# Loading the cross stage's first inputs during attention, and spreading a batch's output sums ahead of the mixing of the batch before

## The diff under test

The first inputs of the cross block (its weights, the bias, the first context, the output projection's weights, the output sums of batches 0 and 1, the tokens of batch 0) are loaded by SyncE late in attention's list of steps, and GpSimd makes the spreading matrix `id_r` there, where ScalarE made it in the cross block. They lie in an arena of 72 KB per partition, over attention's inputs and projection weights, which are used for the last time before. The third block's buffers lie in the same arena. In the list of the cross block, batch 0's `o_proj` goes behind the energies of batch 1, and `o_t` of batch b + 1 goes ahead of `mix` of batch b. The tokens of batch 1 have a buffer of their own from the start, since `wo_t` no longer passes through it.

```diff
+class Ahead:
+    def __init__(self, nc, ctx, arena):
...
+        self.c_raw = arena.at("c_raw", [P, CC, T], F32, 0)
+        self.wx_raw = arena.at("wx_raw", [P, 2, CC, DX], F32, 4 * KB)
+        self.on_sb = [arena.at(f"on_sb{i}", [P, KC, T], F32, (8 + 8 * i) * KB) for i in range(2)]
+        self.x_sb = [arena.at(f"x_sb{i}", [P, TILES, D], F32, (24 + 8 * i) * KB) for i in range(2)]
+        self.wo_raw = arena.at("wo_raw", [P, KC, D], F32, 40 * KB)
+        self.id_r = arena.at("id_r", [P, B * KC, DK, HEADS // KC], F32R, 64 * KB)
...
+def load_outputs(sp, ahead, o_dram, b):
+
+    for k in range(KC):
+        heads = o_dram[b, k * HEADS // KC:(k + 1) * HEADS // KC]
+        sp.dma_start(ahead.on_sb[b % 2][:, k], heads[:, 0:DK].rearrange("h d t -> d h t")).then_inc(ahead.on_in[b % 2], 16)
...
     at += [(8 * PER_BATCH * b - 33.0, "load_x", b) for b in range(1, B)]
+    at += [(104.0 + 2 * n, "ahead", n) for n in range(6)] + [(119.0, "ahead_id", 0)]
...
+            def load_ahead(n):
+
+                if n == 0:
+                    wait_full(sp, ("proj_v", ROUNDS - 2, TILES - 1))
+                    wait_full(sp, ("proj_k", ROUNDS - 1, 2))
+                    for i in range(2):
+                        sp.wait_ge(filled[i], 16 * PIECES * KC // 2)
+                    sp.dma_start(ahead.wx_raw[:, 0], late["wxq_t"].rearrange("(k p) n -> p k n", p=P)).then_inc(ahead.wx_in, 16)
+                    sp.dma_start(ahead.wx_raw[:, 1], late["wxk_t"].rearrange("(k p) n -> p k n", p=P)).then_inc(ahead.wx_in, 16)
+                    sp.dma_start(ahead.bias[:, 0:1], late["bxq"]).then_inc(ahead.wx_in, 16)
+                    sp.dma_start(ahead.bias[:, 1:2], late["bxk"]).then_inc(ahead.wx_in, 16)
+                if n == 1:
+                    sp.dma_start(ahead.c_raw[:], late["ctx_t"][0].rearrange("(k p) t -> p k t", p=P)).then_inc(ahead.c_in, 16)
+                if n == 2:
+                    sp.dma_start(ahead.wo_raw[:], late["wo_t"].rearrange("(k p) n -> p k n", p=P)).then_inc(ahead.wo_in, 16)
+                if n == 3:
+                    load_outputs(sp, ahead, o_dram, 0)
+                if n == 4:
+                    sp.dma_start(ahead.x_sb[0][:], late["x"][0].rearrange("(i p) f -> p i f", p=P)).then_inc(ahead.x_in[0], 16)
+                if n == 5:
+                    load_outputs(sp, ahead, o_dram, 1)
...
+                if kind == "ahead_id":
+                    wait_full(pool, ("proj_v", ROUNDS - 2, TILES - 1))
+                    wait_full(pool, ("proj_k", ROUNDS - 1, 2))
+                    pool.tensor_copy(ahead.id_r[:], c.id_f[:].rearrange("p (g h) -> p g h", g=B * KC).unsqueeze(2)
+                                     .broadcast_to([P, B * KC, DK, HEADS // KC])).then_inc(ahead.id_done, 1)
...
-    plan = energies(0) + turned("o_t", 0) + rows("o_proj", 0) + turned("a_t", 0) + energies(1)
+    plan = energies(0) + turned("o_t", 0) + turned("a_t", 0) + energies(1) + rows("o_proj", 0)
     for b in range(B):
-        plan += turned("x1_t", b) + rows("mix", b)
+        plan += turned("x1_t", b)
+        plan += turned("o_t", b + 1) if b + 1 < B else []
+        plan += rows("mix", b)
         if b == B - 1:
             plan += last_part(b - 1)
         else:
-            plan += turned("a_t", b + 1) + turned("o_t", b + 1) + rows("o_proj", b + 1)
+            plan += turned("a_t", b + 1) + rows("o_proj", b + 1)
         plan += turned("x2_t", b) + [("logit", b)] + energies(b + 2)
...
             sp.dma_start(den[:], o_dram[:, :, DK].rearrange("b h t -> (b h) t")).then_inc(den_in, 16)
-            sp.dma_start(wx_raw[:, 0], wxq_t.rearrange("(k p) n -> p k n", p=P)).then_inc(wx_in, 16)
-            sp.dma_start(wx_raw[:, 1], wxk_t.rearrange("(k p) n -> p k n", p=P)).then_inc(wx_in, 16)
-            sp.dma_start(bias[:, 0:1], bxq).then_inc(wx_in, 16)
-            sp.dma_start(bias[:, 1:2], bxk).then_inc(wx_in, 16)
-            sp.dma_start(c_raw[:], ctx_t[0].rearrange("(k p) t -> p k t", p=P)).then_inc(c_in, 16)
-
-            load_o(0)
-            sp.dma_start(x_sb[:, 1], wo_t.rearrange("(k p) n -> p k n", p=P)).then_inc(wo_in, 16)
-            sp.dma_start(x_sb[:, 0], x[0].rearrange("(i p) f -> p i f", p=P)).then_inc(x_in[0], 16)
+            sp.dma_start(x_sb[1][:], x[1].rearrange("(i p) f -> p i f", p=P)).then_inc(x_in[1], 16)
             sp.dma_start(g_raw[:, :, 0:E], gate_t.rearrange("(k p) e -> p k e", p=P)).then_inc(g_in, 16)
...
-            act.activation(id_r[:], c.id_f[:].rearrange("p (g h) -> p g h", g=B * KC).unsqueeze(2)
-                           .broadcast_to([P, B * KC, DK, HEADS // KC]), ACT.Copy).then_inc(w_hi_done, 1)
```

More of the change, by code:

```diff
@@ L9 @@
+import math
 from contextlib import ExitStack
@@ L55, with __init__, at @@
 MROWS = ROWS + 3
+KB = 1024
+class Arena:
+    def __init__(self, nc, ctx):
+        self.nc, self.base = nc, nc.sbuf_base
+        ctx.enter_context(nc.sbuf_tensor("arena", [P, 72 * KB // 4], F32))
+    def at(self, name, shape, dt, offset):
+        return self.nc.alloc_sbuf_tensor_at(name, shape, dt, offset=self.base + offset)
+class Ahead:
+    def __init__(self, nc, ctx, arena):
+        sem = lambda name: ctx.enter_context(nc.semaphore(name))
+        self.c_raw = arena.at("c_raw", [P, CC, T], F32, 0)
[4 more added lines that the diff above has]
+        self.id_r = arena.at("id_r", [P, B * KC, DK, HEADS // KC], F32R, 64 * KB)
+        self.bias = ctx.enter_context(nc.sbuf_tensor("bias_x", [P, 2], F32))
+        self.wx_in, self.c_in, self.wo_in, self.id_done = sem("wx_in"), sem("c_in"), sem("wo_in"), sem("id_done")
+        self.x_in = [sem(f"x_in{i}") for i in range(2)]
+        self.on_in = [sem(f"on_in{i}") for i in range(2)]
 class Common:
@@ L124, in later, with attention @@
     return [step for *_, step in sorted(out)]
-def attention(nc, c, x_t, wq_t, wk_t, wv_t, parts_dram, o_dram, idx_row, idx_col, atoms, eaw, imp_t, w_t, s_dram):
+def attention(nc, c, arena, ahead, late, x_t, wq_t, wk_t, wv_t, parts_dram, o_dram, idx_row, idx_col, atoms, eaw, imp_t, w_t, s_dram):
     plan, times = attention_plan()
@@ L144, in attention @@
         sem = lambda name: ctx.enter_context(nc.semaphore(name))
[L146 to L150, removed]
+        x_raw = arena.at("x_raw", [P, KC, T], F32, 0)
+        x_hi = arena.at("x_hi", [P, KC, T], F32R, 8 * KB)
+        x_lo = arena.at("x_lo", [P, KC, T], F32R, 16 * KB)
+        w_hi = arena.at("w_hi", [P, 3, KC, D], F32R, 24 * KB)
+        w_lo = arena.at("w_lo", [P, 3, KC, D], F32R, 48 * KB)
         q_st = sb("q_st", [P, STACKS, HR, T], BF16)
@@ L285, in _ @@
                     load_stacks(r)
+                if kind == "ahead":
+                    if r == 3:
+                        for i in range(2):
+                            sp.wait_ge(o_stored[i], 16 * GROUPS * PER_BATCH * 2 // 2)
+                    load_ahead(r)
                 if kind == "fill":
@@ L677, in cross_plan, with cross @@
     return plan
-def cross(nc, c, x, o_dram, ctx_t, wxq_t, wxk_t, bxq, bxk, wo_t, gate_t, x2_dram, logits, g):
+def cross(nc, c, arena, ahead, x, o_dram, ctx_t, gate_t, x2_dram, logits, g):
     plan = cross_plan()
@@ L692, in cross @@
         sem = lambda name: ctx.enter_context(nc.semaphore(name))
-        wo_hi, wo_lo = sb("wo_hi", [P, KC, D], F32R), sb("wo_lo", [P, KC, D], F32R)
-        wx_raw = sb("wx_raw", [P, 2, CC, DX], F32)
+        wo_hi, wo_lo = arena.at("wo_hi", [P, KC, D], F32R, 48 * KB), arena.at("wo_lo", [P, KC, D], F32R, 56 * KB)
+        wx_raw, wo_raw, c_raw, bias, id_r, x_sb, on_sb = (
+            ahead.wx_raw, ahead.wo_raw, ahead.c_raw, ahead.bias, ahead.id_r, ahead.x_sb, ahead.on_sb)
         wx_hi, wx_lo = sb("wx_hi", [P, 2, CC, DX], F32R), sb("wx_lo", [P, 2, CC, DX], F32R)
-        g_raw = sb("g_raw", [P, KC, P], F32)
+        g_raw = arena.at("g_raw", [P, KC, P], F32, 6 * KB)
         g_hi, g_lo = sb("g_hi", [P, KC, P], F32R), sb("g_lo", [P, KC, P], F32R)
-        bias = sb("bias_x", [P, 2], F32)
-        x_sb = sb("x_sb", [P, 2, TILES, D], F32)
-        on_sb = sb("on_sb", [P, 2, KC, T], F32)
         den, den_hi, den_lo = sb("den", [P, T], F32), sb("den_hi", [P, T], F32R), sb("den_lo", [P, T], F32R)
-        id_r = sb("id_r", [P, B * KC, DK, HEADS // KC], F32R)
         t_hi, t_lo = sb("t_hi", [P, 2, KC, T], F32R), sb("t_lo", [P, 2, KC, T], F32R)
-        c_raw = sb("c_raw", [P, CC, T], F32)
         c_hi, c_lo = sb("c_hi", [P, CC, T], F32R), sb("c_lo", [P, CC, T], F32R)
@@ L715, in cross @@
         ps = [ctx.enter_context(nc.psum_tensor(f"ps_c{i}", [P, T], F32)) for i in range(8)]
-        wo_in, wx_in, g_in = sem("wo_in"), sem("wx_in"), sem("g_in")
+        g_in = sem("g_in")
+        wo_in, wx_in, c_in, x_in, on_in = ahead.wo_in, ahead.wx_in, ahead.c_in, ahead.x_in, ahead.on_in
         w_hi_done, w_lo_done = sem("cw_hi_done"), sem("cw_lo_done")
@@ L720, in cross @@
         free = [sem(f"c_free{i}") for i in range(8)]
-        x_in = [sem(f"x_in{i}") for i in range(2)]
```

(61 more changed lines are left out.)

## The computation

```python
x = _layernorm(x + _L0_attn_ref(x, L0_attn_Wq, L0_attn_Wk, L0_attn_Wv, L0_attn_Wo), axis=-1)
x = _layernorm(x + _L0_xattn_ref(x, ctx_1024, L0_xattn_Wq, L0_xattn_bq, L0_xattn_Wk, L0_xattn_bk), axis=-1)
x = _layernorm(x + _L0_ffn_ref(x, ...), axis=-1)
...
# end of _L0_attn_ref
        probs = jax.nn.softmax(scores, axis=-1)
        out = jnp.einsum('bhnrc,bhncd->bhnrd', probs, vw)
        out = out.reshape(B, H, T, dk).transpose(0, 2, 1, 3).reshape(B, T, D)
        return out @ Wo.T
...
# _L0_xattn_ref
    query = jnp.einsum('bnc,dc->bnd', teacher_features, Wq) + bq
    key = jnp.einsum('bnc,dc->bnd', teacher_features, Wk) + bk
    energy = jnp.einsum('bnd,bmd->bnm', query, key)
    attention = jax.nn.softmax(energy, axis=-1)
    x_m = jnp.einsum('bln,bmn->blm', teacher_logits, attention)
    return x_m
```

## Baseline

| what | value |
|---|---|
| time, median of 3 runs | 951.8 us (948.45 to 954.38) |
| the profiled execution: its time, its span | 955.63 us, 953.9 us |
| TensorE granted clock over the span | 0.872 of full speed |
| TensorE matmul busy | 709.7 us, 74% |
| VectorE busy | 550.5 us, 58% |
| ScalarE busy | 338.5 us, 35% |
| GpSimd busy | 188.5 us, 20% |
| DMA moved | 125.58 MB, mean 132 GB/s |
| first load of the cross block issued | at 458.95 us |
| last matmuls of the cross block | at 701.04 us |

### Profiler output for the unedited kernel

The page is one execution under the profiler, slowest core; times in us unless marked ns, Lnnn a source line. Parts: engine busy times, 40 slices in busy tenths (PEclk is TensorE's granted clock), DMA queues, the critical chain, the costliest instruction groups (busy, mean ns, idle before and its releaser), DMA issues. The chain is left out here.

```text
span 953.9 us, 14123 instructions
## 1 busy us (share of the span) xinstructions
PE 709.7 (74%) x4773; PEld 537.3 (56%) x4773; DVE 550.5 (58%) x1829; ACT 338.5 (35%) x591; POOL 188.5 (20%) x184
## 2 busy tenths in 40 slices
PE   5679998899998999989367787887731299999300
PEld 4556666666676666755145576665621278888200
DVE  5477667666566666652367667666659922222265
ACT  4115444433434334447324122221145423333113
POOL 2001200011012333320101010100102332231384
PEclk9799999989998989989777899898965589999755
DMA  7876868456686556551722130201044355555476
GB/s 224 166 155 122 229 169 210 114 154 177 169 206 125 119 110 124 107 84 47 230 78 67 56 99 1 85 5 44 1 155 154 104 161 168 163 166 144 131 229 212
DMA packets 65480, 125.58 MB, mean 132 GB/s; under 512 B 14531, under 2 KB 29635, under 8 KB 62339
## 3 DMA queue, kind: packets, MB, share of 16 engines
q1 hardware_dynamic: 52819, 105.54, 40.5%
q0 software_dynamic: 10288, 18.75, 8.4%
q10 hardware_dynamic: 2304, 0.40, 0.3%
HBM read 75.93 MB, written 48.23 MB: 130 GB/s over the span
## 5 line engine op out<-in xcount | busy, mean ns | idle before, releaser
L473 DVE CUSTOM_DVE_ANT_0 masked<-ps_s,mask 128x256 bf16<-128x256 f32 (+1 forms) x512 | 173.5, 385 | 121.7 <-PE ps_s L584 121.2
L409 ACT ACTIVATE probs<-ps_e 128x512 f32<-128x512 f32 (+1 forms) x256 | 125.3, 543 | 139.9 <-PE ps_e L610 128.2
L584 PE MATMUL ps_s<-k_st,q_st 96*128 96x256 bf16 (+1 forms) x512 | 91.9, 277 | 24.2 <-DVE n_max L473 15.3
L603 PE MATMUL ps_e<-q_st,k_st 99*128 99x256 bf16 (+1 forms) x512 | 95.0, 268 | 5.1 <-DMA q_st<-m_part 4.7
L1299 DVE TENSOR_TENSOR l_lo<-ps_x,l_hi 128x512 fp32r<-128x512 f32 x39 | 27.0, 692 | 98.3 <-ACT l_hi L1200 98.3
L349 POOL DMA_INDIRECT s_dram<-e_value,e_index x32 | 50.6, 1582 | 117.0 <-DMA s_dram<-e_value,e_index 106.7
L603 PEld LDWEIGHTS ps_e<-q_st,k_st 99*128 99x128 bf16 x512 | 48.5, 101 | 33.9 <-issue 8.5
L584 PEld LDWEIGHTS ps_s<-k_st,q_st 96*128 96x128 bf16 x512 | 34.0, 102 | 54.2 <-DVE n_max L473 23.8
L646 PE MATMUL ps_o<-probs,v_sb 128*17 128x256 f32 (+1 forms) x1024 | 56.8, 364 | 0.7 <-ACT probs L409 0.7
L1165 POOL DMA_INDIRECT xg<-x_dram,pair_token x39 | 38.9, 997 | 90.1 <-PE ps_x L1351 75.8
L1188 ACT ACTIVATE s_raw<-ps_x 128x512 f32<-128x512 f32 x39 | 23.3, 597 | 84.1 <-PE ps_x L1366 84.1
(11 more groups left out here) (229 smaller groups left out, 1479.7 us busy)
## 6 DMA issues: line engine op xcount, KB each, us to landing
parts_dram<-parts SPq DMA_DIRECT2D x32, 384.0 KB, 2.6
y_dram<-s_raw SPq DMA_DIRECT2D x39, 256.0 KB, 2.0
s_dram<-x_raw SPq DMA_DIRECT2D x16, 512.0 KB, 3.8
o_dram<-o_sb SPq DMA_DIRECT2D x32, 256.0 KB, 4.1
s_raw<-s_dram SPq DMA_DIRECT2D x16, 512.0 KB, 4.1
k_st<-parts_dram SPq DMA_DIRECT2D x16, 384.0 KB, 6.4
q_st<-parts_dram SPq DMA_DIRECT2D x16, 384.0 KB, 7.9
x_raw<-in_x_t SPq DMA_DIRECT2D x4, 1024.0 KB, 11.7
```

The lines of the kernel that those rows point to most:

```text
L409: act.activation(probs[:, head % SLOTS, c0:c1], ps_e[e % 3][:, 0:c1 - c0], ACT.Exp).then_inc(exp_done, 1)
L473: last = dve.tensor_tensor_reduce(out=masked[:, s % 2, n * width:(n + 1) * width], in0=ps_s[s % 2][:, n * width:(n + 1) * width], in1=mask ...
L584: mm = pe.matmul(ps[:, n * width:(n + 1) * width], q_st[0:ROWS, r % STACKS, h, i * P:(i + 1) * P], k_st[0:ROWS, r % STACKS, h, (i + 1) * P ...
L603: mm = pe.matmul(ps_e[e % 3][:, c0:c0 + width], k_st[0:MROWS, r % STACKS, h, j * P:(j + 1) * P], q_st[0:MROWS, r % STACKS, h, j * P:j * P ...
```

## Forecast, written ahead of the run

The prediction took the cross stage to hold the path alone, between attention's barrier and the experts. Savings of 8 + 32 + 3 make 43 us, loads may cost attention 1 us: 910 us, between 900 and 924.

## Measured

Run time went down by 4.0%.

The kernel now takes 911.63 us (median of 4 runs, 908.39 to 918.29), against 950.36 us for the kernel before (4 runs). The ratio is 0.9596, with a 95% interval of 0.9532 to 0.966. The profiled execution took 908.39 us, with a span of 906.6 us.

The account below looks back on a forecast made before the run.

Parts of the forecast that it names:

- The spreading ahead of the mixing: Cross stage, batches 1 to 3: output sums spread before mixing save 6.8 + 2 + 1.9, about 10.7 us each, 32 us.
- The clock's part: Output projection's first row, batches 1 to 3: run at the slower clock after the 6.83 us gap, costing about 2 us.
- The early loads: Start of the cross stage: with inputs resident, the first projection copy runs near 465.1 instead of 473.07, 8 us saved.
- The order of batch 0: Batch 0: batch 1's energies fill the 8.79 us gap, but some 5 us of normalisation is uncovered; net 3 us saved.
- The loads in attention: Attention: the early loads issued there may cost it 1 us.
- the first half of the feared end: Attention's tail: 4 MB of loads hold up its maxima and output stores; with the other half, about 965 us.
- The other half of the feared end: Cross stage: VectorE, about 38 us of work per batch in a period of 43, becomes the limit and eats the gain.

## Looking back

### Why the prediction was right

The main cause of the gain is the new order of the cross block. Before, VectorE multiplied and split a batch's output sums after TensorE had finished mixing the batch before, and TensorE waited 6.8 us for them ahead of the output projection; now VectorE does so during that mixing. With the new order, and the inputs still loaded late, the kernel took 917.32 us against 952.05 us: 34.7 us less, of some 39 us for the whole change.

- **The spreading ahead of the mixing was forecast at 10.7 us for each of three batches, 32 us.** Measured with the early loads in place, the cross block took 236.57 us in the old order and 202.87 us with the spreading of batches 1 to 3 moved, 33.7 us less; by the medians of the runs it is 36.2 us (947.56 - 911.4). The gap of 6.83 us ahead of the output projection is gone, and twelve matmuls of its first row take 2.88 us (607.05 to 609.93) where they took 4.85 us (599.78 to 604.63). In the old order VectorE spent the first 2.2 us of the gap on the map's low part and the normalisation (538.48 to 540.68, batch 1), and the gap ended when ScalarE had made the sums' last high part (545.21). The spreading's eight matmuls do fall into the gap before the mixing: from the start of the transposes to that of the mixing it is 4.96 us with them (589.39 to 594.35) and was 4.58 us without (572.01 to 576.59). What the forecast left out is the mixing's own first row, which in batch 1 ran after a gap of 2.67 us and took 4.43 us (576.59 to 581.02), and much the same in batch 2; with the spreading in that gap it takes 2.89 us (551.96 to 554.85).
- **The clock's part was forecast at 2 us per batch.** With matmuls of no use put into the gap, so that TensorE stayed at the full clock, the cross block of the old order fell by 6.8 us. Up to the last logits, which ran slower with the gap filled, it fell by 8.8 us, 2.9 us per batch: some 2 us in the output projection's first row, as forecast, and 1.2 us in the mixing's first row in two of the three batches. So the clock is about a quarter of this part of the gain, which up to the last logits was 35.4 us, and the wait is the rest. The granted clock of the projection's first row was 0.56 of full speed after the gap and 1.00 with the gap filled. From the second group of four matmuls of 512 columns to the third it was 1.70 us after the gap (537.98 to 539.68), 1.2 columns per ns, and 0.94 us with the gap filled (534.37 to 535.31), 2.2 columns per ns. The Trainium skill, page "TensorE: Matmul & The Clock Gate", section "What's actually happening", says that a gate sets the array's clock to 1.2 or 2.4 GHz by how busy the array has been; the two rates are near these two levels.
- **The early loads (the cross block's first inputs, fetched during attention) were forecast at 8 us at the block's start.** The first energy matmul comes 8.90 us after the block's first load in place of 17.73 us, 8.8 us sooner, and the block with the early loads alone is 9.0 us shorter. The path was the one forecast, a little longer: the denominators' load was put at 2.3 us, and their reciprocal starts 2.78 us after its issue; it takes 3.35 us, and the first projection is copied 6.70 us after the issue where 6.2 us were forecast. In time, though, the early loads with the old order saved only 4.5 us, and taking them out of the whole change cost 5.7 us.
- **The order of batch 0 (its output projection behind batch 1's energies) was forecast at a net 3 us.** With its output projection alone put back ahead of its map and the next energies, the block took 202.87 us against 199.36 us, 3.5 us more. In the runs this doesn't show (911.4 us against 911.63 us), so that the order of batch 0 shortens the kernel is not shown. The normalisation that nothing covers now is there, as forecast: TensorE waits 5.24 us for it, and its next sixteen transposes take 3.65 us where they had taken 1.91 us. Nor is the old gap of 8.79 us filled whole: TensorE waits 4.29 us for the first map before it goes on to the energies.
- **The loads in attention were forecast to cost 1 us.** Attention alone took 476.12 us with them and 475.85 us without: 0.3 us, less than the runs differ. So the first half of the feared end, that the loads hold up attention's tail, did not come.
- **The other half of the feared end was that VectorE becomes the limit.** From one mixing to the next it is busy 36.41 us of 42.39 us. It does fall behind while it works on the output sums, for 5.3 us, but each of the mixing's four rows takes TensorE 2.7 us and VectorE 1.5 us, so it has nearly caught up at the end, and TensorE goes on to the transposes and the output projection without a wait.

The time forecast, 910 us, lies 1.6 us from the measured one, but this is closer than its parts were. By the medians of the runs the early loads gave 4.5 us in place of 8, the spreading of batches 1 to 3 gave 36.2 us in place of 32, and the order of batch 0 gave nothing that shows in place of 3: the misses cancel in part, and that is luck. The traces give other sizes. In the block the three parts make 9.0 + 33.7 + 3.5 = 46.2 us, where 43 us were forecast; the medians differ by 38.7 us. Between the two profiled executions the difference is 47.2 us (955.63 - 908.39): the one before lies 5.3 us above its median and the one after 3.2 us below. Attention is not what takes the difference, as its run alone shows; the experts' stretch varies from 249.14 to 251.84 us among the traces. Where some 5 us of the loads' gain are lost (by the interval they saved between 1.7 and 7.8 us of time), or whether they are only the difference between executions, stays open.

### What to carry to other kernels

Where TensorE waits for a run of elementwise work, look for a stretch of long matmuls in which the elementwise engine is idle a part of every row, and put the work there, if its inputs are ready: here 5.3 us of VectorE moved and 11 us per batch came back, because the wait, the slow matmuls after it and a second small gap all went with it. Price a gap of TensorE as the wait plus the slow row behind it (here 6.8 us and 2 us), and check that the engine that takes the work on has caught up by the end of the stretch. Inputs that don't depend on the stage before can be loaded in that stage's tail at almost no cost (here 0.3 us), but what is saved is only the time to the last input that must still come late.

### What the hardware showed that was not expected

- The same wait can leave a different clock behind it. Before the last logits TensorE waited 4.77 us in both kernels, and the transposes behind the wait were slow in both. Then the clock came back at once before, and not after the change. From the windows of the kernel before, and then of the kernel after, the stretch from these transposes to the experts' first matmul (the third figure from the end is the granted clock):

```profile
692.94:704.52 11.58, 7.21 (x33) 5.85 (x33) 5.94 (x34) 2.99 (x5) 0.10 (x1) 0.79 0.26 97
```

```profile
643.67:657.01 13.34, 8.98 (x32) 7.11 (x33) 5.94 (x34) 2.98 (x5) 0.10 (x1) 0.63 0.24 85
```

  The same 33 or so matmuls took 1.8 us more, at a granted clock of 0.63 against 0.79. This gives back 1.8 us of the change's gain. The old order with the filled gap shows it too, with 13.50 us for this stretch, so it doesn't come from the new order as such. All four traced kernels whose gaps ahead of the output projections are closed or filled take 13.3 to 13.5 us for it, and both with open gaps take 11.58 us; why is not shown. Earlier in the block it is the other way round: after the same wait of 2.68 us the mixing's first row in batches 1 and 2 was granted 0.61 with the gaps open and 1.00 with the gaps filled.
- A subtraction of VectorE with two operands in SBUF took longer while GpSimd worked. The denominators' low part took 2.44 us before, from 469.86 to 472.30, while GpSimd's subtraction for the context ran from 469.40 to 471.76. After the change GpSimd was done at 461.69, and the same instruction took 0.69 us at 464.48. First the kernel before, then, in a fence of its own, the kernel after:

```profile
469.40 2.36 POOL L794 TENSOR_TENSOR c_lo<-c_raw,c_hi 128x1024 fp32r<-128x1024 f32 x1 [45.45 <-ACT c_hi L830]
...
469.86 2.44 DVE L887 TENSOR_TENSOR den_lo<-den,den_hi 128x512 fp32r<-128x512 f32 x1 [0.84 <-ACT den_hi L824]
```

```profile
459.33 2.36 POOL L844 TENSOR_TENSOR c_lo<-c_raw,c_hi 128x1024 fp32r<-128x1024 f32 x1 [17.94 <-ACT c_hi L878]
...
464.48 0.69 DVE L935 TENSOR_TENSOR den_lo<-den,den_hi 128x512 fp32r<-128x512 f32 x1 [0.70 <-ACT den_hi L874]
```

  After the change the reciprocal, with one operand, ran beside GpSimd for 1.3 us and took 3.35 us; before it ran with GpSimd idle and took 3.34 us. The Trainium skill, page "SBUF — State Buffer", section "SBUF: two separate sides", says that the two engines share one pair of ports, which one of them holds for a whole instruction when VectorE has two SBUF inputs and GpSimd reads SBUF; the trace agrees, as the slow subtraction ended at 472.30, 0.54 us after GpSimd's, and takes 0.69 us by itself.
